# Last sums of one of four token chunks on TensorE and ScalarE instead of VectorE

**Profiler page.** One profiled execution on the slowest core, in us unless ns is written; L12 is line 12 of the kernel. 1 busy time (PEld: TensorE's weight loads), 2 busy tenths in 40 slices (PEclk: granted clock), 3 DMA queues, 4 the chain that ended last, 5 costly groups with the idle time before them and its releaser, 6 DMA issues.

```text
span 449.3 us, 7305 instructions
## 1 busy us (share of the span) xinstructions
PE 378.3 (84%) x2419; PEld 179.3 (40%) x2470; DVE 309.4 (69%) x722; ACT 223.6 (50%) x498; POOL 268.5 (60%) x242
## 2 busy tenths in 40 slices
PE   8885788999999999999989989997876576999810
PEld 2432443444434434444435334432334325566500
DVE  3786787766777777777876898875366548566614
ACT  1650245777767666666667755667841110333200
POOL 7375084487569779559588358769712460166750
PEclk9998898999999999999999999999995688999965
DMA  8596564102804107916005100003600102123118
GB/s 218 113 268 153 113 143 85 27 1 63 188 2 81 30 0 150 304 38 97 14 1 94 16 2 9 8 14 120 217 18 14 36 29 59 50 95 93 49 45 276
DMA packets 30459, 37.45 MB, mean 83 GB/s; under 512 B 4757, under 2 KB 25045, under 8 KB 30101
## 3 DMA queue, kind: packets, MB, share of 16 engines
q1 hardware_dynamic: 24378, 29.91, 27.8%
q0 software_dynamic: 2240, 4.21, 3.1%
q10 hardware_dynamic: 3808, 2.92, 2.3%
HBM read 28.56 MB, written 12.75 MB: 92 GB/s over the span
## 4 chain that ended last, share of the span: by engine, by line
PE 60%; DVE 18%; DMA 5%; POOL 5%; ACT 5%; issue 4%; SPq 1%; DVEq 0%; POOLq 0%; ACTq 0%
PE ps_av L1128 14%; PE ps_slot L1020 11%; PE ps_st L1099 11%; DVE neg_max L1346 7%; PE ps_slot L1024 5%; ACT probs L910 4%; PE ps_st L1203 3%; PE ps_slot L1213 3%; PE ps_slot L1159 2%; POOL probs L732 2%; PE ps_st L1205 2%; DMA x_sb<-in_L_attn_x_dram 2%; PE ps_st L1107 2%; PE ps_av L1205 1%; PE ps_st L1041 1%
## 5 line engine op out<-in xcount | busy, mean ns | idle before, releaser
L910 ACT ACTIVATE probs<-ps_st 128x512 f32<-128x512 f32 (+3 forms) x384 | 168.5, 494 | 104.1 <-PE ps_st L1099 98.0
L1346 DVE TENSOR_REDUCE neg_max<-ps_slot 128x1 f32<-128x640 f32 (+7 forms) x184 | 175.9, 989 | 56.2 <-PE ps_slot L1024 54.1
L732 POOL TENSOR_TENSOR probs<-probs,f_all 128x960 f32<-128x960 f32 (+2 forms) x65 | 123.8, 1904 | 10.3 <-ACT probs L910 5.5
L1020 PE MATMUL ps_slot<-k_stack,q_stack 128*128 128x512 bf16 (+3 forms) x366 | 97.4, 334 | 10.3 <-DVE neg_max L1346 5.2
L1099 PE MATMUL ps_st<-q_stack,k_stack 128*128 128x512 bf16 (+3 forms) x369 | 99.0, 327 | 3.7 <-ACT probs L910 2.9
L1128 PE MATMUL ps_av<-probs,v_all 128*9 128x512 f32 (+3 forms) x768 | 81.0, 496 | 2.7 <-POOL probs L732 1.8
L729 POOL TENSOR_SCALAR_AFFINE_SELECT probs<-probs 128x512 f32<-128x512 f32 x58 | 37.0, 639 | 69.6 <-ACT probs L910 69.4
L1024 PE MATMUL ps_slot<-b_all,flip_b 128*128 128x240 bf16 (+2 forms) x288 | 67.6, 259 | 1.3 <-DVE neg_max L1346 0.6
L1099 PEld LDWEIGHTS ps_st<-q_stack,k_stack 128*128 128x128 bf16 x384 | 34.5, 98 | 73.8 <-ACT probs L910 54.0
L1020 PEld LDWEIGHTS ps_slot<-k_stack,q_stack 128*128 128x128 bf16 x384 | 36.5, 100 | 44.3 <-DVE neg_max L1346 13.3
L737 POOL DMA_INDIRECT slots<-token_rows,slot_no x32 | 33.3, 1040 | 32.1 <-DVEq L1534 24.2
(11 more groups left out here) (188 smaller groups left out, 399.3 us busy)
## 6 DMA issues: line engine op xcount, KB each, us to landing
q_stack<-q_parts SPq DMA_DIRECT2D x21, 192.0 KB
slots<-in_c_rows_dram SPq DMA_DIRECT2D x4, 528.0 KB, 9.7
probs<-slots SPq DMA_DIRECT2D x8, 264.0 KB, 2.7
parts<-in_c_rows_dram SPq DMA_DIRECT2D x4, 512.0 KB, 9.6
q_stack<-parts SPq DMA_DIRECT2D x4, 512.0 KB, 5.5
k_stack<-k_parts SPq DMA_DIRECT2D x14, 128.0 KB
f_all<-g_vec ACTq DMA_DIRECT2D x1, 1536.0 KB, 10.9
q_parts<-part_all SPq DMA_DIRECT2D x16, 96.0 KB, 3.3
```

Of the source, the lines that this page charges most:

```text
L732: pool.tensor_tensor(pr, pr, f_of[:, n % (H // HG), :, fo:fo + hi - lo], ALU.mult).then_inc(near_done, 1)
L910: act.activation(probs[:, u % PBUF, g, c0:512], ps_st[:, ST_NO[what] % 3, c0:512], ACT.Exp, scale=SCALE).then_inc(exp_done, 1)
L1020: pe.matmul(ps_slot[:, slot, o + lo:o + hi], q_stack[:, buf, t // MT, g, t % MT * P:(t % MT + 1) * P], k_stack[:, buf, lo // CW, g, 0:hi - ...
L1346: dve.tensor_reduce(neg_max[:, t // MT, heads[0]:heads[-1] + 1, t % MT], src, AX.X, ALU.max, negate=True).then_inc(slot_used, 1)
```

**Starting point.**

| what | us |
|---|---|
| median of the runs | 449.73 |
| the profiled execution's own time | 450.82 |
| its span | 449.3 |
| TensorE busy in the span | 378.3 |
| VectorE busy in the span | 309.4 |
| VectorE busy in 440.00 to 445.00 | 4.23 |
| TensorE busy in 425.00 to 430.00 | 2.05 |
| TensorE busy from 430.00 on | 0.00 |

**Reference program.**

```python
x = x + attention(layernorm(x))
h = layernorm(x)
w_topk, e_topk = top_k(softmax(h @ Wr), 2)
...                                   # each expert: gelu(a @ Wg) * (a @ Wu) @ Wd + rows
contrib = w_topk[:, None] * exp_out * keep[:, None]
combined = h + contrib.reshape(N, 2, H).sum(axis=1)
out = where(overflow[:, None], fallback(h), combined)
x = x + out
```

**Modification.** Chunk 3 (`LATE_SUM`) leaves VectorE's loop. TensorE adds it in one bank by three products with the identity, in float32: the chunk of `x1`, and each half of `both`. ScalarE copies the bank to `x1`. Ahead of these products TensorE runs 72 warming matmuls, of bfloat16 ones over 512 columns. SyncE loads the chunks in the order 0, 3, 1, 2 and stores them in the order 0, 1, 3, 2.

```diff
--- before.py
+++ after.py
@@ -36,8 +36,10 @@
 MT = TPB // NM
 PART_OUT, REST_OUT, NEXT_OUT = 8 * 16, 4 * 16, 4 * 16
 MAX_PARTS = 2
-WARM_FIRST, WARM_PROJ, WARM_SLOTS = 24, 10, 8
+WARM_FIRST, WARM_PROJ, WARM_SLOTS, WARM_SUMS = 24, 10, 8, 72
 NBUF = 3
+
+LATE_SUM = 3
 PBUF = 4
 ROW = C + 4
 SCALE = float(D) ** -0.5
@@ -457,6 +459,8 @@
         both_in = [sem(f"both_in{i}") for i in range(NCH)]
         first_added = sem("first_added")
         sum_done = sem("sum_done")
+        late_ps = sem("late_ps")
+        late_sum = sem("late_sum")
         out_done = sem("out_done")
         ew_in = sem("ew_in")
         es_in = [sem(f"es_in{i}") for i in range(2)]
@@ -657,12 +661,15 @@
             for i in range(2):
                 sp.wait_ge(scattered[i], 64 * E_NUM // 2)
             pairs = parts[0:2 * B * T, :].rearrange("(t p k) c -> p t k c", p=P, k=2)
-            for c in range(NCH):
+            for c in (0, LATE_SUM, 1, 2):
                 r = slice(c * CH, (c + 1) * CH)
                 sp.dma_start(both[:, r, :, :], pairs[:, r, :, :]).then_inc(both_in[c], 16)
-            for c in range(NCH):
+            for c in (0, 1, LATE_SUM, 2):
                 r = slice(c * CH, (c + 1) * CH)
-                sp.wait_ge(sum_done, c + 1)
+                if c == LATE_SUM:
+                    sp.wait_ge(late_sum, 1)
+                else:
+                    sp.wait_ge(sum_done, c + 1)
                 sp.dma_start(out_tiles[:, r, :], x1[:, r, :]).then_inc(out_done, 16)
             sp.wait_ge(out_done, 16 * NCH)
 
@@ -953,6 +960,9 @@
             gelu(E_NUM - 2, 1)
             gelu(E_NUM - 1, 0)
             gelu(E_NUM - 1, 1)
+            act.wait_ge(late_ps, 1)
+            act.activation(x1[:, LATE_SUM * CH:(LATE_SUM + 1) * CH, :],
+                           ps_av[:, :].rearrange("p (t c) -> p t c", t=CH), ACT.Copy).then_inc(late_sum, 1)
 
 
         @block.tensor
@@ -1242,6 +1252,16 @@
             down(E_NUM - 1, 1)
 
 
+            keep_warm(WARM_SUMS, ps_st[:, 2, :])
+            r = slice(LATE_SUM * CH, (LATE_SUM + 1) * CH)
+            pe.wait_ge(e_gated, 2 * E_NUM)
+            pe.matmul(ps_av[:, :], ident, x1[:, r, :].rearrange("p t c -> p (t c)"), start=True, stop=False)
+            pe.wait_ge(both_in[LATE_SUM], 16)
+            for k in range(2):
+                mm = pe.matmul(ps_av[:, :], ident, both[:, r, k, :], start=False, stop=(k == 1))
+            mm.then_inc(late_ps, 1)
+
+
         @block.vector
         def _(dve):
             own = [0]
@@ -1694,7 +1714,7 @@
             gate(E_NUM - 1, 1, 1)
             scale_rows(E_NUM - 1, 1, E_NUM // 2 - 1)
 
-            for c in range(NCH):
+            for c in range(LATE_SUM):
                 r = slice(c * CH, (c + 1) * CH)
                 dve.wait_ge(both_in[c], 16)
                 dve.tensor_tensor(both[:, r, 0, :], both[:, r, 0, :], both[:, r, 1, :], ALU.add).then_inc(first_added, 1)
```

**Effect.** The kernel now needs 2.5% more time.

The kernel with the change takes 460.79 us (median of 10 runs, 459.17 to 462.54) against 449.24 us before (10 runs): a ratio of 1.025, 95% interval 1.0223 to 1.0276. It is 11.5 us slower. The forecast was 450.5 us, 449.7 to 451.3.

What follows compares the result with a forecast made beforehand. The end was taken as bounded by one chain: DMA gathers of 4 chunks, VectorE's adds, stores. A later last store, +0.7 us, and perhaps +0.3 for two stores together gave 450.5 us, range 449.7 to 451.3.

Steps and rivals of the forecast that it cites:

- the time of a warming matmul: TensorE's warming loop before the three products: a matmul every 0.21 to 0.22 us, 72 take 15.5 us, ending about 443.4.
- The strongest way to a slower end: At the kernel's end: warming loop or products late by another half microsecond, both last stores wait; 451.2 us.
- no gain on VectorE: VectorE's sums at the end: the 1.5 us removed become waiting for the third load; VectorE ends where it did.
- the sizes of the moved sum: Chunk 3 on TensorE and ScalarE: three products 2.6 us, to 446.0; ScalarE's pass 0.60 us, to about 446.65.
- two terms for the pair of last stores: SyncE's end: chunk 2's store out about 447.1, behind ScalarE's pass at 446.65; perhaps +0.3 us for two stores together.

**Why the prediction was wrong.**

The main cause of the 11.5 us is the warming loop on TensorE: with one matmul in it a turn takes 0.388 us, not the 0.216 us of the matmul. With the 72 matmuls written out instead of looped the kernel took 450.4 us, 1.0018 times the kernel before (0.9986 to 1.005), where the change took 460.79.

**The term that was mis-sized: the time of a warming matmul.** The prediction said that a warming matmul repeats every 0.21 to 0.22 us, so that 72 take 15.5 us and end soon after the load of chunk 3 has landed. It took that pace from a loop of ten turns early in the kernel before, 2.32 us in all. That loop is no longer than a burst that runs faster: in the kernel after, too, the first nine turns took 1.72 us. All later ones took 0.388 us, so 62 x (0.388 - 0.216) = 10.7 us came on top. The three products started at 452.6 instead of about 441.9, and nothing stood behind them to hide it: ScalarE's pass ended at 456.1, and both last stores wait for it in SyncE's order. The span ended 3.8 us later, at 459.9.

The kernel before showed this already, in a row that the sum didn't use: its first warming loop of 24 turns, in the timeline of the first 11 us.

```profile
1.59 9.37 PE L964 MATMUL ps_st<-part_all,ones_b 128*128 128x512 bf16 x24 [1.59 <-POOL part_all L673]
```

9.37 / 24 = 0.39 us a turn, with the granted clock at 1.00. By an estimate from that pace 72 turns take 28 us and end about 456; with 2.6 us for the products, 0.6 for the pass and the 2.9 us from the last sum to the end, the span ends near 462 us, where it had ended at 449.3.

**It is the loop's control, not the matmul and not the clock.** With 128 columns instead of 512 in each turn the turns still took 0.39 us and the kernel 463.3 us. With two matmuls in each of 36 turns, a turn took 0.43 us, just their own time, and the kernel 451.5 us. So a turn takes the longer of its matmuls and some 0.39 us of control, which is all that a turn needs besides them. The clock did not fall in the change: the granted clock reads 1.00 in both long stretches of the loop and while the products run (busy times of PE, PEld, DVE, ACT and POOL, then the clock, the DMA share and GB/s; PE reads 0.00 in the loop as this trace lacks the records of its matmuls, and PEld, their weight loads, has all 72).

```profile
428.00:440.00 12.00, 0.00 (x0) 3.05 (x32) 1.03 (x3) 0.00 (x0) 4.39 (x5) 1.00 0.38 124
440.00:452.00 12.00, 0.00 (x0) 2.94 (x32) 3.21 (x5) 0.00 (x0) 0.00 (x0) 1.00 0.39 123
452.00:456.00 4.00, 2.83 (x6) 1.22 (x8) 0.00 (x0) 0.53 (x1) 0.00 (x0) 1.00 0.00 0
```

The Trainium skill, "TensorE: Matmul & The Clock Gate", section "Wait — 56ns, not 53.3ns?", states 215.7 ns from start to start for back-to-back matmuls of 512 columns at 2.4 GHz. The written-out form agrees, with 0.216 us. The Trainium skill, "Runtime: NRT & Kernel Launch", section "Instruction fetch mechanics", calls control flow at run time expensive, and says that kernels prefer full unrolling where possible; here the turns of the loop cost 10.7 us more than the written-out form. One reason that it gives, a fetch by DMA of a branch's target that is not at hand, does not show in the trace after the change: from 434 to 452 us, some 46 turns, not one packet moved on an instruction queue.

**The strongest way to a slower end was named too small.** The prediction put it at 451.2 us, half a microsecond of lateness in the loop or the products. The direction was that one; the size was some twenty times larger, since nothing bounded the pace of a turn but the ten-turn row.

**What held: no gain on VectorE.** The prediction said that the 1.5 us taken from VectorE come back as a wait, since the chunk that leaves it is loaded second. With the warming left out the kernel took 450.1 us, 1.0015 times the time before (0.9991 to 1.004); VectorE stood 1.55 us for the third load and ended 9.93 us after the first load's issue, against 9.94 before. The loads arrive 1.5 us apart, and VectorE kept pace with them already.

**What held: the sizes of the moved sum.** The three products were put at 2.6 us and ScalarE's pass at 0.60. After the change they took 2.85 (452.60 to 455.45) and 0.60. ScalarE was to end 0.3 us behind VectorE (446.65 against 446.38). With the loop written out it ended at 444.82, 10.40 us after the first load's issue, half a microsecond behind VectorE's 9.93. From the pass to the end of the span 3.8 us passed after the change (456.08 to 459.9) and 3.9 with the loop written out, where 2.9 had passed behind VectorE's last sum before: the prediction's two terms for the pair of last stores, some 0.45 and 0.3 us, came to about 0.9. By the single traces the span with the loop written out ends 1.4 us later behind the last expert product than before (24.7 us after its start, against 23.3). The median of 450.4 us lies at the forecast 450.5, and its interval sets it apart neither from 1.4 us more nor from no change.

**What to carry to other kernels.**

Price a loop by the time of a turn, read from a loop that is longer than its first burst, and not by the work inside: here a TensorE loop with one matmul took 0.388 us a turn where the matmul needs 0.216, and two matmuls to a turn hid it. Filler put ahead of work in order on the same engine must end before the work's data arrive, so bound it by its slowest seen pace. Before an engine is relieved of work at the end of a kernel, see whether its inputs come any sooner: with four loads 1.5 us apart, less adding was only more waiting.

**What had not been expected of the hardware.**

- The first nine turns of the loop ran back to back (1.72 us for nine, about 0.2 us each) and the later ones 0.388 us apart. The loop at the very start of the kernel, with nothing ahead of it on TensorE, took 0.38 to 0.45 us from its first turns. With 128 columns to a turn the first seven matmuls were over in 0.83 us, and the later ones came 0.39 us apart as well. That fits turns prepared while TensorE was still busy with the 16 expert products; no run isolates it, and which part of the control takes the 0.39 us was not tried either.
- The granted clock read 1.00 through all 72 turns of 512 columns. In the run with 128 columns to a turn it read 1.00 in 425 to 430 us, 0.61 in the next 5 us and 0.50 after that, while matmuls kept coming every 0.39 us: this warming loop left the three products at 1.2 GHz, and they took about 5.4 us instead of 2.85.
